# Attention values normalised by group, and an output block with fewer steps, in a fused transformer layer

## The diff under test

wo and the bias are centred once at the start by ScalarE (each row of wo, and bo, less its mean over the 256 columns), so that y has mean zero. The bias enters the wo product as a product of a row of ones with the bias row. ScalarE sums the squares of y / 16 while it reads psX, and then copies y out of psX. x1 = y * rstd + x is one VectorE step. The values of a group and of half of the tokens are turned and normalised together, in psX, once the group has been summed: for the first three groups during the score stages (BESIDE), for the last one ahead of the output blocks. oT is a ring of four, and turning back takes half of the tokens at once. psA's bank 2 is left by the values. The feed-forward products behind the last group are dealt out anew over eleven steps.

```diff
+O_RING = 4
-MID_PRODUCTS = (1, 1, 0, 0, 2, 2, 1, 1, 1, 1)
-MID_MAXIMA = (0, 0, 0, 0, 0, 0, 0, 1, 2, 3)
+MID_PRODUCTS = (1, 1, 1, 1, 1, 1, 1, 1, 1, 1, 0)
+MID_MAXIMA = (0, 0, 0, 0, 0, 0, 0, 0, 1, 2, 3)
+BESIDE = {(g, 9): [("turn_out", g, 0)] for g in range(NG - 1)}
+BESIDE |= {(g, 10): [("normal", g, 0)] for g in range(NG - 1)}
+BESIDE |= {(g + 1, 1): [("turn_out", g, 1)] for g in range(NG - 1)}
+BESIDE |= {(g + 1, 2): [("normal", g, 1)] for g in range(NG - 1)}
+BESIDE |= {(2, 4): [("turn_back", 0, 0)], (2, 6): [("turn_back", 0, 1)]}
+        steps += [(0, x) for x in BESIDE.get((g, qd), [])]
-OUT_STAGES = [("turn_out", 0), ("split_x", 5), ("residual", 3), ("turn_x1", 6), ("times_wo", 2),
-              ("y_spread", 2), ("add_x", 3), ("y_mean", 2), ("normal", 0), ("scaled", 4), ("turn_back", 1),
-              ("x1_spread", 3), ("x1_mean", 3)]
+OUT_STAGES = [("split_x", 3), ("turn_x1", 4), ("times_wo", 0), ("add_x", 1), ("y_square", 0),
+              ("scaled", 2), ("x1_spread", 1), ("x1_mean", 1)]
+def turned_back(b_pair, c):
+    return [[("turn_out", NG - 1, c)], [("normal", NG - 1, c)], [("turn_back", b_pair, c)]]
-    early = staged(range(CB), OUT_STAGES)
+    early = turned_back(1, 0) + staged(range(CB), OUT_STAGES)
...
 TensorE
+            def turn_out(b, g, c):
+                pe.wait_ge(oT_ready, b * NG * NC + (g * NC + c + 1))
+                x_read(b, "turn_out", g, c)
+                for n in range(CB):
+                    mm = nc.tensor.transpose(psX[:, n * P:(n + 1) * P],
+                                             oT[:, (g * NC + c) % O_RING, n * P:(n + 1) * P], ident[:])
+                mm.then_inc(ot_mm, 1)
             def times_wo(b, t):
+                pe.wait_ge(onT_ready, b * KT * NC + ((KT - 1) * NC + t // CB + 1))
+                x_read(b, "times_wo", t)
+                nc.tensor.matmul(psX[:, 0:D], ones[0:1, 0:P], bo_row[:], start=True, stop=False)
                 for k in range(KT):
+                    mm = nc.tensor.matmul(psX[:, 0:D], onT[:, k, t * P:(t + 1) * P],
+                                          wo[:, k, :], start=False, stop=(k == KT - 1))
                 mm.then_inc(wo_mm, 1)
...
 ScalarE
+            def turn_back(b, k, c):
+                act.wait_ge(ont_mm, FROM + b * KT * NC + (k * NC + c + 1))
+                act.wait_ge(wo_mm, FROM + b * NT)
+                nc.scalar.activation(onT[:, k, c * CH:(c + 1) * CH], psX[:, :], copy,
                                      scale=float(D) ** -0.5).then_inc(onT_ready, 1)
+            def y_square(b, t):
+                act.wait_ge(wo_mm, FROM + b * NT + (t + 1))
+                act.wait_ge(y_squared, b * NT + t)
+                nc.scalar.activation(ysq[:], psX[:, 0:D], ACT.Square, scale=float(D) ** -0.5,
+                                     accum_out=yss[:, t:t + 1]).then_inc(y_squared, 1)
+                act.wait_ge(x1_ready, FROM + b * NT + max(0, t - 1))
+                nc.scalar.activation(y[:, t % 2, :], psX[:, 0:D], copy).then_inc(y_ready, 1)
...
 VectorE
-                nc.vector.tensor_tensor(y[:, t % 2, :], psX[:, 0:D], bo_b[:], ALU.add).then_inc(y_ready, 1)
-                nc.vector.bn_stats(bn2[:, t, :], y[:, t % 2, :]).then_inc(y_bn, 1)
-                nc.vector.bn_aggr(mv2[:, t, :], bn2[:, t, :]).then_inc(y_stats, 1)
-                nc.vector.tensor_scalar(z[:, t % 2, :], y[:, t % 2, :], mv2[:, t, 0:1], rt2[:, t:t + 1],
-                                        ALU.subtract, ALU.mult).then_inc(z_ready, 1)
-                nc.vector.tensor_tensor(x1[:, t, :], z[:, t % 2, :], x_res[:, t, :], ALU.add).then_inc(x1_ready, 1)
+                nc.vector.scalar_tensor_tensor(out=x1[:, t, :], in0=y[:, t % 2, :], scalar=rt2[:, t:t + 1],
+                                               in1=x_res[:, t, :], op0=ALU.mult, op1=ALU.add).then_inc(x1_ready, 1)
```

More of the change, by code:

```diff
@@ L152, in batch_steps @@
     mid, gated, nexts = [], up_tile(0)[2:], nexts[n_early:]
-    for stage, n, m in zip(staged(range(CB, NT), OUT_STAGES), MID_PRODUCTS, MID_MAXIMA):
+    for stage, n, m in zip(turned_back(1, 1) + staged(range(CB, NT), OUT_STAGES), MID_PRODUCTS, MID_MAXIMA):
         take, products = products[:n], products[n:]
@@ L183 @@
          + spread([(1, ("max", 0, u)) for u in range(NA)],
-                  [("turn_weights", n) for n in range(2 * KT)] + [("quantise", 2)]
+                  [("turn_weights", n) for n in range(2 * KT)] + [("centre", k) for k in range(KT + 1)] + [("quantise", 2)]
                   + [("turn_weights", n) for n in range(2 * KT, 3 * KT)], 0.1, 0.9)
@@ L192, in before, with x_before @@
     return sum(x[0] == name for x in LAST[:LAST.index((other, t))])
+X_STEPS = ("turn_queries", "turn_queries_max", "turn_out", "turn_back", "times_wo")
+X_ORDERS = [[x for x in order if x[0] in X_STEPS] for order in (WHOLE, LAST)]
+assert X_ORDERS[0] == X_ORDERS[1]
+def x_before(*step):
+    i = X_ORDERS[1].index(step)
+    return X_ORDERS[1][i - 1] if i else None
 def rope_tables():
@@ L229, in build @@
         bqkv = sb("bqkv", [P, NQKV])
-        bo_b = sb("bo_b", [P, D])
+        bo_row = sb("bo_row", [1, D])
         w1T = sb("w1T", [P, KT, HT * P], F16)
@@ L254, in build @@
         probs = sb("probs", [P, RING, GH, CH])
[L255 to L258, removed]
+        oT = sb("oT", [P, O_RING, CH])
+        o_both = sb("o_both", [P, 2, KT * T])
+        on = o_both[:, 0, :].rearrange("p (t d) -> p t d", d=D)
+        onT = o_both[:, 1, :].rearrange("p (k n) -> p k n", k=KT)
+        rsum = sb("rsum", [P, CB * GH])
+        ysq = sb("ysq", [P, D])
         y = sb("y", [P, 2, D])
-        z = sb("z", [P, 2, D])
+        yss = sb("yss", [P, NT])
+        wmean = sb("wmean", [P, KT + 1])
         xs = sb("xs", [P, 2, D])
@@ L267, in build @@
         outb = sb("outb", [P, 2, D])
-        bn1, bn2, bn3, bn4 = (sb(f"bn{i}", [P, NT, 6]) for i in range(4))
-        mv1, mv2, mv3, mv4 = (sb(f"mv{i}", [P, NT, 2]) for i in range(4))
+        bn1, bn3, bn4 = (sb(f"bn{i}", [P, NT, 6]) for i in (0, 2, 3))
+        mv1, mv3, mv4 = (sb(f"mv{i}", [P, NT, 2]) for i in (0, 2, 3))
         ve1, ve2, ve3, ve4 = (sb(f"ve{i}", [P, NT]) for i in range(4))
@@ L276, in build @@
         raw = probs[:].rearrange("p a b c -> p (a b c)")[:, 0:3 * HT * D].rearrange("p (w n) -> p w n", w=3)
-        q16 = oT[:].rearrange("p a b -> p (a b)").bitcast(F16)[:, 0:3 * HT * D].rearrange(
+        q16 = o_both[:].rearrange("p a b -> p (a b)").bitcast(F16)[:, 0:3 * HT * D].rearrange(
             "p (w n) -> p w n", w=3)
@@ L302, in build @@
             "ot_mm", "rsum_ready", "on_ready", "ont_mm", "onT_ready", "wo_mm"))
-        y_ready, y_bn, y_stats, y_var, y_rstd, z_ready = (sem(n) for n in (
-            "y_ready", "y_bn", "y_stats", "y_var", "y_rstd", "z_ready"))
+        y_ready, y_squared, y_var, y_rstd = (sem(n) for n in ("y_ready", "y_squared", "y_var", "y_rstd"))
+        w_mean, centred = sem("w_mean"), sem("centred")
         x1_ready, x1_bn, x1_stats, x1_var, x1_rstd = (sem(n) for n in (
@@ L404, in _ @@
             sp.dma_start(wo[:], Wo.rearrange("(k p) n -> p k n", p=P)).then_inc(weights, 16)
-            sp.dma_start(bo_b[:], bo.rearrange("(a n) -> a n", a=1).to_broadcast([P, D])).then_inc(weights, 16)
+            sp.dma_start(bo_row[:], bo.rearrange("(a n) -> a n", a=1)).then_inc(weights, 16)
             sp.wait_ge(kpad_zero, NG)
@@ L467, in turn_keys, with x_read @@
                 turn_tokens(psA[:, 0, :], GH).then_inc(qta_mm, 1)
+            def x_read(b, *step):
+                name, *args = x_before(*step) or ("down",)
+                if name == "turn_queries":
+                    pe.wait_ge(qta_ready, b * NG + (args[0] + 1))
+                elif name == "turn_queries_max":
+                    pe.wait_ge(qtb_ready, b * NG + (args[0] + 1))
+                elif name == "turn_out":
+                    pe.wait_ge(on_ready, FROM + b * NG * NC + (args[0] * NC + args[1] + 1))
+                elif name == "turn_back":
+                    pe.wait_ge(onT_ready, b * KT * NC + (args[0] * NC + args[1] + 1))
+                elif name == "times_wo":
+                    pe.wait_ge(y_ready, b * NT + (args[0] + 1))
+                else:
+                    pe.wait_ge(z2_ready, FROM + b * NT)
             def turn_queries(b, g):
-                if g == 2:
-                    pe.wait_ge(z2_ready, FROM + b * NT)
-                pe.wait_ge(qtb_ready, b * NG + (g - 1))
+                x_read(b, "turn_queries", g)
                 turn_tokens(psX[:], GH * g).then_inc(qta_mm, 1)
@@ L478, in turn_queries_max @@
                 pe.wait_ge(msplit, FROM + (b * NG + g) * 5 + 5)
[L479 to L482, removed]
+                if g > 0:
+                    x_read(b, "turn_queries_max", g)
                 turn_tokens(psX[:] if g else psA[:, 0, :], GH * g).then_inc(qtb_mm, 1)
@@ L548, in values, with times_wo, turn_x1 @@
                 mm.then_inc(pv_done, 1)
-            def turn_out(b, t, nxt):
```

(93 more changed lines are left out.)

10 lines of the change are left out of this document (removed).

## The computation

```python
def layer(x):                       # x: 4 batches x 1024 tokens x 256, f32
    x = x + layernorm(attention(layernorm(x)))
    return x + layernorm(ffn(layernorm(x)))

def attention(x):                   # 16 heads of 16, 4 key/value heads, rotary positions, causal
    q, k, v = rope(x @ Wq + bq), rope(x @ Wk + bk), x @ Wv + bv
    o = softmax(mask(q @ k.T)) * 256 ** -0.5 @ v
    return o @ Wo + bo

def ffn(x):                         # weights rounded to -1, 0, 1; hidden width 704
    return (sigmoid(x @ w1.T) * (x @ w2.T)) @ w3.T
```

## Where the time went without the edit

| what | value |
|---|---|
| time, median of 3 runs | 902.31 us (902.3 to 902.61) |
| the profiled execution's own time, its span | 902.52 us, 900.7 us |
| TensorE (PE) busy | 758.1 us (84%) |
| VectorE (DVE) busy | 648.5 us (72%) |
| ScalarE (ACT) busy | 501.8 us (56%) |
| GpSimd (POOL) busy | 277.4 us (31%) |
| chain that ended last, shares of the span | PE 55%, DVE 15%, issue 13%, ACT 9%, POOL 6% |

### Profiler output for the unedited kernel

The page is one execution under the profiler, slowest core; times in us unless marked ns, Lnnn a source line. Parts: engine busy times, 40 slices in busy tenths (PEclk is TensorE's granted clock), DMA queues, the critical chain, the costliest instruction groups (busy, mean ns, idle before and its releaser), DMA issues.

```text
span 900.7 us, 16953 instructions
## 1 busy us (share of the span) xinstructions
PE 758.1 (84%) x4742; PEld 346.6 (38%) x4742; DVE 648.5 (72%) x1357; ACT 501.8 (56%) x1086; POOL 277.4 (31%) x473
## 2 busy tenths in 40 slices
PE   3669999987796999997877899998779799987875
PEld 2323333443443333353435333344335333333433
DVE  4996789665785788768587778966578678736554
ACT  4417777664333787674352677766443477776341
POOL 2001221213555112114266222121355511124366
PEclk9798999998999999999899999999899999999979
DMA  6130000010003000000000300001000200000001
GB/s 192 35 106 1 2 1 1 2 36 13 1 7 116 22 1 2 1 13 24 13 1 31 114 2 1 1 2 36 13 1 13 82 1 1 2 0 1 1 1 48
DMA packets 19713, 21.24 MB, mean 24 GB/s; under 512 B 2720, under 2 KB 17312, under 8 KB 19616
## 3 DMA queue, kind: packets, MB, share of 16 engines
q1 hardware_dynamic: 19616, 20.06, 7.4%
HBM read 11.67 MB, written 4.19 MB: 18 GB/s over the span
## 4 chain that ended last, share of the span: by engine, by line
PE 55%; DVE 15%; issue 13%; ACT 9%; POOL 6%; DMA 1%; SPq 1%; DVEq 0%; ACTq 0%; POOLq 0%
PE psF L545 15%; PE psA L501 10%; PE psF L522 9%; PE psF L611 7%; DVE pmax L874 6%; ACT probs L721 6%; PE psA L449 4%; PE psX L583 3%; POOL rt L1035 2%; PE psA L504 2%; PE psA L562 2%; POOL outb L1100 1%; DVE z L970 1%; ACT qtb L710 1%; PE psX L455 1%
## 5 line engine op out<-in xcount | busy, mean ns | idle before, releaser
L874 DVE TENSOR_REDUCE pmax<-psA 128x4 f32<-128x512 f32 x576 | 361.1, 682 | 91.4 <-PE psA L504 49.0
L721 ACT ACTIVATE probs<-psF 128x512 f32<-128x512 f32 (+3 forms) x768 | 323.0, 499 | 143.7 <-PE psF L522 142.0
L522 PE MATMUL psF<-qtb,kpad 128*128 128x512 bf16 (+3 forms) x768 | 229.5, 332 | 21.6 <-ACT probs L721 7.4
L501 PE MATMUL psA<-kpad,qta 128*128 128x512 bf16 x576 | 221.6, 392 | 23.6 <-DVE pmax L874 18.1
L1066 POOL TENSOR_SCALAR_AFFINE_SELECT probs<-probs 128x512 f32<-128x512 f32 x128 | 85.9, 671 | 366.8 <-ACT probs L721 366.8
L522 PEld LDWEIGHTS psF<-qtb,kpad 128*128 128x128 bf16 x768 | 73.3, 98 | 123.0 <-ACT probs L721 64.8
L545 PE MATMUL psF<-probs,vones 128*32 128x512 f32 (+3 forms) x1152 | 110.3, 493 | 1.8 <-POOL probs L1066 1.2
L501 PEld LDWEIGHTS psA<-kpad,qta 128*128 128x128 bf16 x576 | 55.1, 98 | 144.5 <-DVE pmax L874 102.4
L1033 POOL TENSOR_SCALAR ve<-mv 128x1 f32<-128x1 f32 (+1 forms) x104 | 21.8, 210 | 175.4 <-DVE mv L920 126.4
L1089 POOL TENSOR_TENSOR probs<-gt,probs 128x512 f16<-128x512 f32 x48 | 55.4, 1155 | 28.1 <-ACT probs L766 28.1
L1035 POOL TENSOR_TENSOR rt<-ve,neghalf 128x1 f32<-128x1 f32 (+1 forms) x104 | 61.0, 587 | 8.7
(11 more groups left out here) (99 smaller groups left out, 863.4 us busy)
## 6 DMA issues: line engine op xcount, KB each, us to landing
x_pre<-in_L_attn_x SPq DMA_DIRECT2D x8, 512.0 KB, 4.4
kpad<-ktall SPq DMA_DIRECT2D x64, 64.0 KB, 2.0
x_res<-in_L_attn_x SPq DMA_DIRECT2D x4, 1024.0 KB, 8.0
out<-outb SPq DMA_DIRECT2D x32, 128.0 KB, 1.7
probs<-in_L_ffn_w SPq DMA_DIRECT2D x2, 640.0 KB, 7.8
probs<-in_L_ffn_w SPq DMA_DIRECT2D x1, 704.0 KB, 8.9
wqkv<-in_L_attn_Wq SPq DMA_DIRECT2D x1, 256.0 KB, 4.7
wo<-in_L_attn_Wo SPq DMA_DIRECT2D x1, 256.0 KB, 8.2
```

The costliest lines, as they stand in the source:

```text
L501: mm = nc.tensor.matmul(psA[:, bank, :], qta[:, g % 2, qi * P:(qi + 1) * P], kpad[:, g, :, j * P:(j + 1) * P], start=True, stop=(j < qi))
L522: nc.tensor.matmul(psF[:, U % S_BANKS, 0:CH - skip], kpad[:, g, h, j * P:(j + 1) * P], qtb[:, g % 2, c * CH + skip:(c + 1) * CH], start=Tr ...
L721: nc.scalar.activation(probs[:, Q % RING, h, 0:n], psF[:, U % S_BANKS, 0:n], ACT.Exp).then_inc(exp_done, 1)
L874: nc.vector.tensor_reduce(pmax[:, qi, :, j], psA[:, max_bank(g, u, banks)[0], :].rearrange("p (h k) -> p h k", h=GH), AX.X, ALU.max).then_ ...
```

## Measured

Run time went up by 2.0%.

| kernel | median us | lowest to highest | ratio to before (95% interval) |
|---|---|---|---|
| before | 902.46 | 902.3 to 904.08 | 1 |
| changed | 920.85 | 917.63 to 924.86 | 1.0197 (1.0176 to 1.0217) |

The change costs 18 us. The profiled execution took 924.86 us (span 923.1), the slowest of the four; its mean granted clock is 0.942, that of the quickest 0.952, that of the profiled one before 0.962.

The account below looks back on a forecast made before the run. TensorE nearly fills the score stages (40.25 of 42 us). Per batch, 4 us off the 28 us stage, 3 off the last group, 4 onto earlier groups: 3 us, 12 over four batches, 902.3 to 890 us; range 876 to 903.

Parts of the forecast that it names:

- the row's price: On TensorE, each block's bias row costs half of the four wo passes, 0.77 us at most, about 3.5 us a batch.
- VectorE's relief: Per block, bias addition (421 ns), statistics (427 ns) and normalising (476 ns) leave VectorE ahead of x1: 10.6 us a batch.
- The moved turns: Value turns for six of eight blocks move into full score stages: about 4 us a batch more, turns back included.
- The way in which it was to end on the other side: ScalarE's two readings of y hold up exponentials and the next block in the last group: about 910 us; slower 0.14.

## Afterwards

### Why the prediction was wrong

The main cause is the bias row: the product of ones with a row of bias, over one partition, that the change puts ahead of each wo product. Put alone into the kernel before, it took the time from 901.2 to 929.5 us; left out of the changed kernel, and the bias with it, it brought the ratio from 1.020 to 0.986. Without it the change is a gain. More than half of the row's cost, and the sign of the outcome, hang on its having one partition: with the same bias product over 128 partitions the kernel before took 913.9 us, and the changed kernel 899.8 us beside 902.0 us.

- **The step that failed: the row's price.** The prediction took the row for half of the wo passes, 0.43 us a block and 3.5 us a batch, "if passes run as back to back ones do". They don't. TensorE's weights for the next product are loaded ahead while a product over 128 partitions runs, 0.21 us ahead of the wo products. Into the row and out of it this stops: its first load, and the first wo load behind it, start only with their own product, in all 32 blocks. A block took 0.83 us more with the row of one partition and 0.44 us more with the product over 128. Over four batches the row alone cost 28 us in place of 14, and the product over 128 partitions 12 us, near the price that the prediction gave the row; with it the changed kernel came out inside the predicted range. The load itself is not longer: 186 ns on average for one partition, 190 ns for 128 in the kernel before with either bias product. By the Trainium skill's page "TensorE: Matmul & The Clock Gate", section "LDWEIGHTS (loading the stationary operand)", the time of a load goes by its columns and not by its partitions; the trace agrees. By the Trainium skill's page "TensorE: Matmul & The Clock Gate", section "The mechanism", a load is pulled ahead of running products where it goes to another group of rows of the array or to a background buffer; from traces it adds that a load overlaps with a running product only where the row groups differ. Here loads over the same 128 partitions ran ahead and those next to the single row did not, so that narrower rule does not hold in this kernel, and the measurement decides.
- **What VectorE's relief is worth: right in direction, too large.** The prediction counted three VectorE steps less for each block, 1.32 us or 10.6 us a batch, and booked 7 us a batch in the last group and the stage behind it. The row's 3.5 us has no term of its own in that sum; 10.6 less 3.5 is 7.1. With the new y alone (ScalarE squares and copies it, x1 is one step), in the old order and without the row, the kernel took 891.7 us beside 901.2 us: 2.4 us a batch. So the sum would have been too good even with the row at its price. One part of this is seen: ahead of x1 now stand ScalarE's square and the reading of its sum, 0.38 and 0.20 us a block, which the prediction put at nothing. A fourth VectorE step that went, 175 ns, and 0.1 us off the fused one, it didn't count. By these means the steps up to x1 are some 1.0 us a block shorter, an estimate, and not 1.32. That VectorE's busy time fell by just 1.32 us a block, from 648.5 to 606.3 us, is chance, as other steps became longer: scaling x1 took 755 ns in place of 636. What takes the rest of the relief is not shown. x1's one step waited 5.3 us in all for GpSimd's root in the kernel with the new y alone, and 51.6 us in the changed kernel.
- **The moved turns: right in direction, a little too dear.** The prediction put 4 us a batch on the earlier groups for them. In the profiled runs the first three groups took 2.9 us a batch longer in the changed kernel, and 3.3 us with the values turned by group but y made as before. In that second kernel the last group gave back 2.2 us a batch, and the whole took 906.0 us beside 902.6 us. In the changed kernel the last group became 2.5 us a batch longer, where the prediction had it 3 us shorter, and the stage behind it, booked as 4 us shorter, kept its length.
- **The way in which it was to end on the other side.** The prediction named ScalarE, which reads y twice before the one bank comes free, as what could make it slower, about 910 us. The wait is there: TensorE stood 1.42 us for y ahead of the second block. But with both readings and no row the kernel was faster than before, in the old order and in the new, so they are not the cause by themselves. With the row, where the wo products stand close together, TensorE's clock fell to 0.50 behind that wait, and four wo passes took 2.07 us in place of 1.03. Dealing these blocks out wider, with the row kept, brought 920.9 down to 905.0 us.
- **The range.** 876 to 903 us left no room for a term of 14 us that is twice as large; no row of the kernel before showed a product over one partition.

How row and close dealing share the 18 us can't be split into two numbers: removing either takes back 16 us or more, and the two were not removed together. Their meeting point seems to be the clock: with the bias product over 128 partitions TensorE's wait ahead of it was the same 12.0 us in all, but the mean clock was 0.960 to 0.970 in place of 0.942 to 0.952. Which is the main one is settled by the order of before, where the row alone loses 28 us without the close dealing, and by the changed order, which is faster than before without the row.

### What to carry to other kernels

A small product put into a stream of large ones costs what it does to its neighbours: read the distance between the products on either side of it, and see whether weight loads still start ahead of their products. A bias that enters as a product fared better on as many partitions as the products around it, and still cost 12 us in the kernel before; the engine that reads the result anyway can add it. The addition on VectorE had cost 421 ns off TensorE's path (the wo products stood idle 0.4 us in all 32 blocks together), and the row took 0.83 us on it. When steps are taken out of a chain, count those that replace them on another engine. When one bank is handed between two engines, try dealing other work between its uses: here it brought back 16 of 18 us.

### What the runs showed of the hardware

- Weight loads ran ahead of their products between products over 128 partitions, 0.21 to 0.22 us behind products of 256 and 512 columns in the rows shown, and not at all between one over 128 and one over a single partition, in either direction. Why the number of partitions has this effect no run here shows; heights between 1 and 128 were not tried.
- A short starvation of TensorE can be paid twice: in the changed kernel it was busy 1.07 us of 2 in one stretch, then 1.34 us at a granted clock of 0.56, and the clock was 0.50 (1.2 GHz) in the next two. It need not be: with the bias product over 128 partitions it was busy 0.71 us of 2 at the same step, and the clock stayed at 1.00. What decides between them is not shown.
- Mean clock and time go together from run to run: the changed kernel took 917.6 us at 0.952 and 924.9 us at 0.942. The new y with the row, values block by block as before, shows that a lower mean clock is not needed for the loss: 918.2 us at 0.969.
